# Audio tower with routed experts: the threshold search takes three separate counts and a table of outcomes, and the experts' rows leave TensorE in two halves

### What does this kernel compute?

```python
def _L0_ffn_ref(x, Wr, W1, b1, W2, b2):
    E, F, CAP = (8, 512, 1024)
    N = Bb * Tt                                   # 4096 tokens
    x_flat = x.reshape(N, Dd)
    logits = x_flat @ Wr
    probs = jax.nn.softmax(logits, axis=0)        # over the tokens
    vals, idx = jax.lax.top_k(probs.T, C)         # C = 1024 tokens of each expert
    selected = x_flat[idx]
    h = jax.nn.gelu(jnp.einsum('ecd,edf->ecf', selected, W1) + b1[:, None, :], approximate=False)
    out_e = jnp.einsum('ecf,efd->ecd', h, W2) + b2[:, None, :]
    weighted = vals[..., None] * out_e
    output = jnp.zeros_like(x_flat).at[idx.reshape(-1)].add(weighted.reshape(-1, Dd))
    return output.reshape(Bb, Tt, Dd)
```

### What does the change do?

In the search the three comparisons become three operations with buffers of their own, and TensorE counts each by itself. While it counts, VectorE forms a table of the next candidates for each of the four outcomes, and the counts then choose in it; the table's winners are the next step's four values. The one-hots of the first expert are made by one operation instead of 32. The matmuls that give an expert's rows signal after four of eight slots; VectorE adds the bias and weighs each half by itself, and GpSimd issues the first four scatters after the first half.

```diff
             def scatter(e, p, first=False):
-                g.wait_ge(sems["y_ok"], e + 1)
+                g.wait_ge(sems["y_ok"], e * 2 + 1)
                 if not first:
                     g.wait_ge(sems["y_out"], e * (16 * CT))
                 g.sem_inc(sems["y_free"], 1)
                 for s in range(CT):
+                    if s == CT // 2:
+                        g.wait_ge(sems["y_ok"], e * 2 + 2)
+                        g.sem_inc(sems["pool_held"], 1)
                     g.indirect_dma_start(orow[:, :], bass.IndirectOffsetOnAxis(ap=add_at[p][:, s:s + 1], axis=0),
                                          y[p][:, s, :], None, compute_op=ALU.add)\
                         .then_inc(sems["y_out"], 16)
...
-            def total(n, mask, rows):
-                t_.wait_ge(sems["cnt_in"], n + 1)
+            def total(n, masks):
                 job = c.job(0)
-                o = slot(job)[:, 0:rows * JB].rearrange("p (r j) -> p r j", j=JB)
-                for j in range(0, NT, JB):
-                    last = mm(o, ones[:, :], mask[:, :, j:j + JB], start=(j == 0), stop=(j + JB == NT))
+                o = slot(job)
+                for k, mask in enumerate(masks):
+                    t_.wait_ge(sems["cnt_in"], n + (k + 1))
+                    rows = o[:, k * E * JB:(k + 1) * E * JB].rearrange("p (r j) -> p r j", j=JB)
+                    for j in range(0, NT, JB):
+                        last = mm(rows, ones[:, :], mask[:, :, j:j + JB], start=(j == 0), stop=(j + JB == NT))
                 done(job, last)
...
                     for k in range(F // P):
                         last = mm(o[:, s * D:(s + 1) * D], eh[:, k, s * P:(s + 1) * P], ew2[p][:, k, :],
                                   start=(k == 0), stop=(k == F // P - 1))
+                    if s + 1 == CT // 2:
+                        last.then_inc(sems["out_half"], 1)
                 done(job, last)
...
-            for k in range(3):
-                v.memset(step_i[:, k, :], (k + 1) << (BITS - 2))
+            for k in range(4):
+                v.memset(nexts[:, k, :], k << (BITS - 2))
+                v.memset(steps4[:, k, :], k << (BITS - 4))
...
             def two_bits():
                 v.drain()
-                v.tensor_tensor(thr_c[:, :, :], thr[:, :].unsqueeze(1).to_broadcast([P, 3, E]), step_i[:, :, :],
-                                ALU.bitwise_or)
-                v.drain()
-                v.tensor_tensor(met[:, :, :].rearrange("p (k e) j -> p k e j", e=E),
-                                pr[:, :, :].unsqueeze(1).to_broadcast([P, 3, E, NT]),
-                                thr_c[:, :, :].bitcast(f32).unsqueeze(3).to_broadcast([P, 3, E, NT]), ALU.is_ge)\
-                    .then_inc(sems["cnt_in"], 1)
-                v.tensor_copy(reached[:, 0, :], thr[:, :])
-                v.tensor_scalar(step_i[:, :, :], step_i[:, :, :], 2, None, ALU.logical_shift_right)
+                for k in range(3):
+                    v.tensor_tensor(met[k][:, :, :], pr[:, :, :],
+                                    nexts[:, k + 1, :].bitcast(f32).unsqueeze(2).to_broadcast([P, E, NT]), ALU.is_ge)\
+                        .then_inc(sems["cnt_in"], 1)
+                v.tensor_tensor(outcome[:, :, :, :], nexts[:, :, :].unsqueeze(1).to_broadcast([P, 4, 4, E]),
+                                steps4[:, :, :].unsqueeze(2).to_broadcast([P, 4, 4, E]), ALU.bitwise_or)
+                v.drain()
+                v.tensor_copy(chosen[:, :, 0, :], outcome[:, :, 0, :])
+                v.tensor_scalar(steps4[:, :, :], steps4[:, :, :], 2, None, ALU.logical_shift_right)
                 filled(c.job(0))
                 add_up(c24[:, :, :].rearrange("p k e -> p (k e)"), 3 * E)
                 v.drain()
 
-                v.scalar_tensor_tensor(reached[:, 1:4, :].bitcast(f32), c24[:, :, :], float(CAP),
-                                       thr_c[:, :, :].bitcast(f32), ALU.is_ge, ALU.mult)
-                v.drain()
-                v.tensor_reduce(thr[:, :].bitcast(f32), reached[:, :, :].bitcast(f32).rearrange("p k e -> p e k"),
-                                AX.X, ALU.max)
+                v.scalar_tensor_tensor(chosen[:, :, 1:4, :].bitcast(f32).rearrange("p m n e -> p m (n e)"),
+                                       c24[:, :, :].rearrange("p n e -> p (n e)").unsqueeze(1).to_broadcast([P, 4, 3 * E]),
+                                       float(CAP), outcome[:, :, 1:4, :].bitcast(f32).rearrange("p m n e -> p m (n e)"),
+                                       ALU.is_ge, ALU.mult)
+                v.drain()
+                v.tensor_reduce(nexts[:, :, :].bitcast(f32), chosen[:, :, :, :].bitcast(f32)
+                                .rearrange("p m n e -> p m e n"), AX.X, ALU.max)
...
-                for j in range(NT):
+                if first:
+                    v.tensor_tensor(lo_hot[:, :, :], iota_b[:, :].unsqueeze(1).to_broadcast([P, NT, P]),
+                                    lo_e[:, :].unsqueeze(2).to_broadcast([P, NT, P]), ALU.is_equal)
+                for j in range(0 if first else NT):
                     v.tensor_scalar(lo_hot[:, j, :], iota_b[:, :], lo_e[:, j:j + 1], None, ALU.is_equal)
...
                 job = c.job(3)
-                o = filled(job)
+                v.tensor_copy(add_at[p][:, :], slot_i[:, ds(e, 1), :].rearrange("p e s -> p (e s)"))
                 w = slot_w[:, ds(e, 1), :].rearrange("p e s -> p (e s)")
-                o3 = o[:, :].rearrange("p (s d) -> p s d", d=D)
-                v.tensor_tensor(o3, o3, eb2[p][:, :].unsqueeze(1).to_broadcast([P, CT, D]), ALU.add)
-                v.tensor_copy(add_at[p][:, :], slot_i[:, ds(e, 1), :].rearrange("p e s -> p (e s)"))
-                v.drain()
-                v.sem_inc(sems["ew_used"], 1)
-                free(job, v.tensor_tensor(y[p][:, :, :], o3, w.unsqueeze(2).to_broadcast([P, CT, D]), ALU.mult))
-                v.drain().then_inc(sems["y_ok"], 1)
+                v.wait_ge(sems[f"ew_in{p}"], (n + 1) * 64)
+                for half in range(2):
+                    if half == 0:
+                        v.wait_ge(sems["out_half"], e + 1)
+                        v.sem_inc(sems["held"], 1)
+                    else:
+                        filled(job)
+                        v.sem_inc(sems["held"], 1)
+                    s0, s1 = half * CT // 2, (half + 1) * CT // 2
+                    o3 = ps[3][:, s0 * D:s1 * D].rearrange("p (s d) -> p s d", d=D)
+                    v.tensor_tensor(o3, o3, eb2[p][:, :].unsqueeze(1).to_broadcast([P, CT // 2, D]), ALU.add)
+                    v.drain()
+                    weigh = v.tensor_tensor(y[p][:, s0:s1, :], o3,
+                                            w[:, s0:s1].unsqueeze(2).to_broadcast([P, CT // 2, D]), ALU.mult)
+                    if half == 1:
+                        free(job, weigh)
+                        v.sem_inc(sems["ew_used"], 1)
+                    v.drain().then_inc(sems["y_ok"], 1)
```

More of the change, by code:

```diff
@@ L278, in audio_tower @@
         BITS = 30
[L279 to L282, removed]
         c24 = sb("c24", [P, 3, E])
@@ L301, in audio_tower @@
         iota_p = sb("iota_p", [P, 1])
-        met = cut([P, 3 * E, NT], bf16)
+        met = [cut([P, E, NT], bf16) for k in range(3)]
+        outcome = cut([P, 4, 4, E], i32)
+        chosen = cut([P, 4, 4, E], i32)
+        nexts = cut([P, 4, E], i32)
+        steps4 = cut([P, 4, E], i32)
         vals = cut([P, E, NT, 5])
@@ L340, in audio_tower @@
                  "rest_ok", "vals_ok", "cnt_in", "rk_in", "hot_ok",
-                 "slots_ok", "ew_in0", "ew_in1", "xg_in0", "xg_in1", "xg_used", "y_ok", "y_out", "y_free", "ew_used"]
+                 "slots_ok", "ew_in0", "ew_in1", "xg_in0", "xg_in1", "xg_used", "y_ok", "out_half", "y_out", "y_free", "ew_used"]
         sems = {n: None if n.startswith("slot") and n[4:].isdigit() else ctx.enter_context(nc.semaphore(n))
@@ L877, in _ @@
                 for k in range(5):
-                    total(n * 5 + k, met, 3 * E)
+                    total(n * 15 + 3 * k, met)
                 c.leave(BITS // 10)
-            total(BITS // 2, gt, E)
+            total(3 * BITS // 2, [gt])
             for n, m in enumerate((eq, sel)):
@@ L1216, in _ @@
             v.reciprocal(all_sum[:, :], all_sum[:, :])
-            v.memset(thr[:, :], 0)
             v.memset(seg32[:, :, 1:NT], 1.0)
@@ L1257, in _ @@
             v.drain()
-            thr_b = thr[:, :].bitcast(f32).unsqueeze(2).to_broadcast([P, E, NT])
+            thr_b = nexts[:, 0, :].bitcast(f32).unsqueeze(2).to_broadcast([P, E, NT])
             v.tensor_tensor(gt[:, :, :], pr[:, :, :], thr_b, ALU.is_gt)
@@ L1296, in _, with one_hots @@
             v.sem_inc(sems["held"], 1)
-            def one_hots(e):
+            def one_hots(e, first=False):
                 v.tensor_copy(lo_e[:, :], lo_f[:, ds(e, 1), :].rearrange("p e j -> p (e j)"))
@@ L1333, in weighted @@
                 job = c.job(3)
-                o = filled(job)
```

(12 more changed lines are left out.)

### What does the profiler show before the change?

How to read it: one execution, slowest core, us unless ns; L and a number is a source line. 1 busy time by engine, 2 the same in 40 slices (tenths; PEclk the granted TensorE clock), 3 DMA queues, 4 the chain that set the end, 5 groups by cost and what they waited for, 6 DMA issues and landing times. The chain is left out here.

```text
span 952.1 us, 12883 instructions
## 1 busy us (share of the span) xinstructions
PE 680.4 (71%) x3940; PEld 444.9 (47%) x3940; DVE 612.8 (64%) x2230; ACT 457.7 (48%) x663; POOL 212.2 (22%) x216
## 2 busy tenths in 40 slices
PE   5566969667995996489999998663220797666680
PEld 3234445345573563157575675442110475554560
DVE  2897558568877776687888879873668654441110
ACT  3773657337764765177867778653000322222210
POOL 0111100001000000001001010001002668888876
PEclk9778979878997997879999999986555798787895
DMA  5200000000000000000000000004000134344433
GB/s 152 76 0 1 0 2 1 1 2 12 2 2 12 1 2 12 1 2 13 1 2 12 2 12 1 13 2 140 10 0 11 42 56 67 66 67 68 67 33 28
DMA packets 34858, 23.72 MB, mean 25 GB/s; under 512 B 8246, under 2 KB 31366, under 8 KB 34768
## 3 DMA queue, kind: packets, MB, share of 16 engines
q0 software_dynamic: 11264, 8.40, 6.6%
q1 hardware_dynamic: 23292, 14.28, 5.3%
q10 hardware_dynamic: 212, 0.08, 0.0%
HBM read 14.36 MB, written 8.39 MB: 24 GB/s over the span
## 5 line engine op out<-in xcount | busy, mean ns | idle before, releaser
L543 ACT ACTIVATE front<-ps 128x1024 f32<-128x1024 f32 x128 | 129.4, 1027 | 53.9 <-PE ps L785 18.4
L635 ACT ACTIVATE front<-front,minus_tau 128x256 f32<-128x256 f32 x256 | 108.7, 497 | 80.9 <-DVE minus_tau L1125 79.6
L543 ACT ACTIVATE back<-ps 128x1024 f32<-128x1024 f32 x72 | 73.7, 1024 | 117.7 <-issue 82.5
L818 PE MATMUL ps<-ident,front 128*128 128x128 f32 x512 | 75.7, 296 | 59.0 <-ACTq L637 31.1
L449 POOL CROSS_LANE_REDUCE more_all<-more 128x3 int32<-128x3 f32 x32 | 14.7, 459 | 428.1 <-DVEq L1062 428.1
L513 POOL DMA_INDIRECT out_dram<-back x64 | 101.5, 1585 | 28.7 <-issue 20.8
L1036 DVE MAX8 top<-front 128x8 f32<-128x256 f32 x256 | 86.8, 411 | 32.5 <-ACT front L543 28.7
L1043 DVE MATCH_REPLACE8 back<-top,front 128x256 f32<-128x256 f32 x256 | 101.4, 409 | 0.0
L818 PEld LDWEIGHTS ps<-ident,front 128*128 128x128 f32 x512 | 62.7, 152 | 79.1 <-ACTq L637 47.9
L1046 DVE MAX8 top<-back 128x8 f32<-128x256 f32 x256 | 86.8, 412 | 2.4
L503 POOL DMA_INDIRECT back<-rows,back x64 | 63.5, 992 | 80.9 <-issue 76.5
(11 more groups left out here) (167 smaller groups left out, 1021.2 us busy)
## 6 DMA issues: line engine op xcount, KB each, us to landing
back<-in_L_ffn_W_dram SPq DMA_DIRECT2D x16, 256.0 KB
front<-in_x_dram SPq DMA_DIRECT2D x4, 750.0 KB, 4.5
rows<-xn SPq DMA_DIRECT2D x8, 256.0 KB, 2.2
out_dram<-h SPq DMA_DIRECT2D x1, 2048.0 KB, 7.7
back<-rows,back POOLq DMA_INDIRECT x64
out_dram<-back POOLq DMA_INDIRECT x64
wqkv<-in_L_attn_W_qkv_dram SPq DMA_DIRECT2D x1, 768.0 KB, 6.0
back<-in_L_ffn_b_dram SPq DMA_DIRECT2D x8, 64.0 KB
```

Of the source, the lines that this page charges most:

```text
L543: a.activation(dst, ps[s][:, 0:cols], func, **kw).then_inc(sems[f"free{s}"], 1)
L635: a.activation(prob[n % 2][:, r, :], sc[n][:, r, :], ACT.Relu, bias=minus_tau[:, n // 2, n % 2 * 4 + r:n % 2 * 4 + r + 1])
L818: last = nc.tensor.transpose(o[:, a_ * 512 + jb * SEQ + it * P:a_ * 512 + jb * SEQ + (it + 1) * P], prob[n % 2][:, 2 * a_ + it, jb * P:(jb ...
```

### How long did it take before?

| What | us |
|---|---|
| time, median of 3 runs (lowest, highest) | 956.36 (954.88, 956.59) |
| profiled execution, its span | 953.96, 952.1 |
| VectorE busy / TensorE busy / GpSimd busy | 612.8 / 680.4 / 212.2 |
| one step of the search, start to start | 3.19 |
| of it the operation that forms the candidates (L1233), to the next start | 0.26 |
| first gather issued | 731.28 |
| output matmuls (L930) of the first expert | 759.01 to 767.10 |
| last one-hot operation (L1308) ahead of the first `weighted` ends | 763.88 |
| last of gather 2 issued, first of scatter 0 issued | 766.25, 772.21 |
| last scatter issued | 946.37 |

### What happened to the run time?

The kernel now needs 0.72% less time.

The kernel after takes 948.82 us (median of 6 runs, 944.94 to 950.03), the kernel before 955.62 us in the same runs (952.96 to 956.61). The ratio is 0.9928, 95% interval 0.9908 to 0.9948: about 6.8 us faster. The profiled execution took 948.94 us with a span of 946.8, where 953.96 and 952.1 stood before.

A forecast was written before the change was run, and what follows sets the result against it. The search was taken as a closed VectorE-TensorE loop, and GpSimd issues as setting the pace behind the first gather. 6.0 + 0.8 - 0.3 + 4.5 = 11 us off 956.4 gave 945.3 us, range 942.5 to 949.5.

The forecast's parts named there:

- Faster, by the search: Threshold search, fifteen steps: a step falls from 3.19 to about 2.8 us, giving 6 us; chance of faster by over 0.2% 0.94.
- How a step gets shorter: One search step: comparisons end after 1.10 us instead of 0.96, counts read after 1.62 for 1.94, table hidden under the wait.
- The tail of the step: Search step, from the read of the counts to the next comparison: 1.17 us for 1.25, two operations growing some 0.1 each.
- The first one-hots: First expert's one-hots on VectorE: 4096 elements in one operation take about 4.4 us for 5.29 in 32, 0.8 us gained.
- The small costs: Four more small memsets take back 0.3 us of the gain.
- The halves, 4.5 us at the first scatter: GpSimd's 5.01 us wait before the first scatter: signalling and weighing the outputs in two parts gains about 4.5 us.
- the first half of the first expert's outputs leaves TensorE near 763: Before the first scatter: TensorE done near 763, VectorE free near 764, its two operations end near 766, GpSimd wants them at 767.
- They stay to the end: From first scatter to the end: GpSimd is nearly gapless and later experts hang on it, so about 4.5 us stay gained.
- The last scatters: At the kernel's last scatters the wait is for the scatter before, so halves give nothing there.

### Why was the prediction right, and where it was wrong?

- **Faster, by the search: right, and this is the main cause.** The forecast was 945.3 us (942.5 to 949.5) from 956.4, 11 us less; measured were 948.82 us beside 955.62, 6.8 less, inside the range and near its upper end. That it lies inside is in part luck: without the 4.5 us of the halves, which did not come, the same sum gives 949.9 us, and the kernel before was itself 0.7 us faster in the later runs. Nearly all of the gain is the threshold search: fifteen steps of 2.82 us for 3.19, 5.64 us in the trace. A kernel with the search and the large one-hot operation but without the halves took 948.03 us, no longer than the whole change.
- **How a step gets shorter: right.** The forecast had the comparisons 0.14 us longer, the counting behind the last one shorter, the table of outcomes hidden under it, and 2.8 us for a step. The counts are read 1.58 us behind the start for 1.94 (forecast 1.62), and VectorE no longer waits for TensorE there. The tail of the step was forecast at 1.17 us and is 1.24, since the maximum over the table takes 0.38 us for 0.21 where 0.1 more was counted. The step is within 0.02 us of the forecast because these two misses, 0.04 and 0.07, partly cancel.
- **The first one-hots: right.** One operation of 4096 elements takes 4.34 us up to the next for 5.21 in 32: 0.87 for a forecast 0.8.
- **The small costs: 0.3 us forecast, near 0.9 measured.** Four more memsets were put at 0.3 us, and they took about 0.1. But from the reciprocal to the first operation of the search it is 1.85 us for 1.33, because a cast that was there before (128x128, beside two copies on GpSimd) now takes 0.74 us for 0.23; it does so in all the traces with the new search that were taken, and why was not tested. The first prefix sums behind the search give back another 0.4 us that was not forecast: VectorE waits 1.11 us for TensorE there, for 0.73. The gain up to the first gather is then 5.66 us by the trace (69.86 to 64.20), where 6.5 were forecast.
- **The halves, 4.5 us at the first scatter: wrong, the largest miss.** The step that failed was "the first half of the first expert's outputs leaves TensorE near 763", read off the matmuls' recorded times. The first scatter gained 1.0 us against the first gather. VectorE was ready and waited 3.82 us, until 9.0 us after the first of the output matmuls; two marks around the wait put all of it on the signal, and the trace has the semaphore updated 5.0 us behind the recorded end of its matmul. With the third gather moved out of the way the same addition came 5.0 us after the first matmul without a wait, and TensorE's 64 matmuls lost their stalls; instead the second expert's rows, whose matmuls then ran beside gathers, were signalled 9.65 us after their first matmul. With TensorE's loop written out nothing changed (3.89 us). So a gather that GpSimd works at in that stretch delays TensorE's signal. The added halves alone, on the kernel before, had the first addition at 767.20, where the forecast counted on 764. Seen again, the kernel before had a hint: its last output matmul ended at 767.10 and VectorE's addition began at 768.52, 1.42 us later, where the second expert's began 0.04 us later. The forecast took the end of the record for the signal. The Trainium skill states in "SBUF — State Buffer", section "Who interferes with whom", that TensorE waits for no other engine at SBUF; that doesn't contradict this, but the signal's delay beside GpSimd's gather is 5 us here all the same, and its path was not found.
- **"They stay to the end": wrong as well.** From the first scatter to the last issue the kernel after needs 1.85 us more. GpSimd's 64 scatter issues sum to 103.4 us for 101.5, because three of them began inside VectorE's product of 1280 elements and were held until it ended (2.48, 2.72 and 2.71 us for 1.55). The change moved the two engines against each other. With that product in four pieces no scatter issue was over 1.65 us, the stretch took 173.53 us for 176.01, and the kernel took 945.23 us, 3.6 less than the kernel after (2.6 by the ratios to the kernel before); 1.67 us of that kernel's gain came ahead of the first scatter. The forecast treated GpSimd's issue time as fixed.
- **The last scatters: right.** They still wait for the landing of the scatter before (2.48 and 2.61 us, 2.56 and 2.51 before), so the halves have nothing to give there.
- **Open.** The kernel before with the halves alone took 952.27 us for 954.68, 0.6 to 3.5 us less by the interval, though the stretch from first to last issue is the same in the two traces (215.12 and 215.09 us). The new search and one-hots without the halves took 948.03 us, beside 948.82 with them. So the halves gave less than the 4.5 us forecast in both, and how much is not settled.

### What carries over to other kernels?

When two engines take turns in a closed loop, split the first one's work so that the second starts on a part, and put table work that needs no result under the wait; here 0.37 us a step, and the small-operation prices of the trace forecast it to 0.02, with two misses that partly cancel. Don't take the recorded end of a group of matmuls for the moment at which others learn of it: look in the same stretch for how long the reader idled behind the last one. When GpSimd's issues set the pace, look for the longest two-input VectorE instruction beside them, and cut it into pieces.

### What did the runs show of the hardware?

- A GpSimd indirect issue that begins while VectorE multiplies two SBUF operands of 1280 elements ends only behind it: 1.43 us from that end for a scatter in all three cases of the kernel after, and up to 2.79 us for an issue of 1.55 in the kernel with TensorE's loop written out. An issue that began before the product was not lengthened (774.48 us, 1.55). Four instructions of 320 elements instead of one of 1280 ended it.
- By the profile's record, TensorE's completion signals can come 5 us late while GpSimd works at a gather, and VectorE's copies in the later experts of the kernel after began 6.4 to 9.2 us behind the recorded end of their matmuls. In the kernel after the release came 1.32 us behind the end of the last gather issue (761.25 and 762.57), with the marks 1.38 us (762.32 and 763.70), with TensorE's loop written out 1.38 us (760.28 and 761.66). That distance is no rule: with the product in four pieces one half was released at 760.05, before that end (761.38), and the other 4.6 us behind it. TensorE itself stalled in the same stretch, several times by 0.2 to 1.1 us, with nothing in the trace that it waited for.
- Beside scatter issues alone the signals were nearly on time: the second expert's addition began 0.04 us behind the last matmul's recorded end in the kernel before (784.53 and 784.57), and the copy of a list 1.0 us behind it in the kernel after (767.37 and 768.35).
